# An adaLN transformer layer on one core: the projection steps' vector and scalar work placed anew, the last batch finished by token tile

## The chip, the cores and the metric

One core of a Trainium2 chip runs the whole kernel. The metric is the device time of one execution in microseconds (us), lower is better. A core has five engines that run side by side, each through its own list of instructions in order, and that wait for each other by semaphores: TensorE (PE, matrix products), VectorE (DVE), ScalarE (ACT), GpSimd (POOL) and SyncE (SP, which issues DMAs here).

## The reference

One layer over x of 16 batches, 256 tokens, 256 columns (in the code B, S, D), all in float32. Cut to what matters here:

```
mod = (silu(c) @ wmod).reshape(16, 6, 1, 256)
sa, ca, ga, sb, cb, gb = mod[:, 0] ... mod[:, 5]
ga, gb = sign * maximum(abs, 0.25)                 # of each
h = layernorm(x) * (1 + ca) + sa
q = rmsnorm(h @ wq_a.T, q_norm_w) @ wq_b.T         # 16 heads of 128 + 64 rotary
kv = h @ wkv_a.T                                   # 64 latent + 64 rotary
... causal attention over 256 tokens, softmax, @ wo.T
x = x + ga * attention
h = layernorm(x) * (1 + cb) + sb
... all 256 tokens of a batch are taken (top_k with K = 256):
processed = gelu(h @ w1 + b1) @ w2 + b2
out = x + gb * (h + processed * sigmoid(h @ router_weight + router_bias))
```

## The kernel before

All of x stays in SBUF. The program has three phases.

**Projection phase** (the first eighth of the time). Sixteen steps, one for each batch, software-pipelined over the engines. In its step `b` each engine does:

- DVE (loop at L1058): `normed(b+3)` subtracts the mean and scales by the reciprocal deviation of a later batch; `keep_k(b-2)` copies turned keys out of PSUM; `absorb(b-1)` computes low parts of folded weights; then some extra piece; last `rows(b)`, which scales batch b's projections by their rms and frees the PSUM banks for batch b+2.
- PE (L681): `turn_x(b+2)` (transposes), `project_x(b+1)` (the product with wq_a and wkv_a, L475; waits for `rows(b-1)`), `absorb(b)` (in eight steps a product that folds two weights: `head_queries` L506/L509 or `head_outputs` L517), `turn_q(b-1)` and `turn_k(b-1)` (L488 to L497).
- ACT (L1359): `modulated(b+2)`, `squares(b+1)` (sums for the rms, after the projection), `absorb(b)` (high parts), `keep_q(b-1)`, then an extra piece.
- POOL (L1552): `rms(b+1)` (a power to -0.5 of ACT's sums), `finish_keys(b)`.

The extra pieces are what the change moves. `statistics(i)` (L772, DVE) takes mean and variance of a group of x (GROUPS: batches 0, 1, 2 to 3, 4 to 7, 8 to 11, 12 to 15); POOL's `token_rstd(i)` makes the reciprocal deviation of it, and DVE's `shift(i)` waits for that. `pe_high(i)` (L1231, ACT) and `pe_low(i)` (L856, DVE) split the rotary query weights in four pieces into a high and a low part: pe_low(i) waits for pe_high(i), and both stand in step 10+i, on ACT behind that step's `squares` and on DVE ahead of its `rows`. `gate_sizes` and `gates` (L870, L880) compute the gates of all batches on 16 partitions; the SP queue stores them (`mod_out_done`) and loads them again by batch.

```
                if 10 <= b < 14:
                    pe_low(b - 10)
                rows(b)
```

A product of float32 accuracy is made of three products of high and low parts (`three`, L434).

**Attention phase**: 16 batches of 8 head pairs. `rotate(0, 0)` on DVE (L914) is its first piece, after PE's `queries(0, 0)`; the projection phase's last steps overlap it.

**Feed-forward phase**: for each batch PE runs `up` (h @ w1, in four groups of two blocks) and `down` (L716), ACT the gelus, DVE `split_act(b, g)` (L1038, the low part of each group's activations, `f_lo`). In `down` each group of two blocks does both token tiles before the next group. Then DVE's `mix` (L1116) adds b2 and combines with the router's weight and h, POOL's `finish` (L1572) multiplies by the gate and adds x, and SP stores the batch.

Of the kernel before, what the change touches and what calls it, by code (L numbers as in the profile page):

```python
# [26 lines left out]
F32 = mybir.dt.float32  # L27
# [4 lines left out]
P = 128  # L32
# [21 lines left out]
def adaln_layer(nc, x, q_norm_w, router_w, router_b, w1, b1, w2, b2, wmod, c_cols, wa_cols, wqn_rows, wqp_cols, wkv_rows,  # L54
# [3 lines left out]
    with ExitStack() as ctx:  # L58
# [143 lines left out]
        f_out = sb("f_out", [P, 2, NT * D])  # L202

# [95 lines left out]
        f_mixed = sem("f_mixed")  # L299
        f_gated = sem("f_gated")  # L300
# [42 lines left out]
        def _(sp):  # L343
            sp.dma_start(ident[:, :], ident_in).then_inc(ld_ident, 16)
# [77 lines left out]
            for b in range(B - 4, B):  # L422
                if b < B - 2:
                    next_g(b, b % 2)
                store(b, b % 2)
            for slot in range(2):
                sp.wait_ge(stored[slot], 16 * (B // 2))
# [3 lines left out]
        def _(pe):  # L431
# [284 lines left out]
            def down(b, slot, first=False, last=False):  # L716

                if not first:
                    pe.wait_ge(f_summed, b)
                for g in range(NF // 2):  # L720
                    if first:
                        pe.wait_ge(f_w, NF // 2 + g + 1)
                    pe.wait_ge(f_lo, (NF // 2) * b + g + 1)
                    for f in (2 * g, 2 * g + 1):
                        for t in range(NT):
                            a = slice(f * S + t * P, f * S + t * P + P)
                            done = three(bank[4 + t][:, 0:D], (act_hi[:, a], act_lo[:, a]),
                                         (w2_hi[:, f * D:f * D + D], w2_lo[:, f * D:f * D + D]), f == 0, f == NF - 1)
                    if g == 1 and not last:
                        turn_h(b + 1, 1 - slot)  # L730
                done.then_inc(f_down, 1)
# [6 lines left out]

            down(0, 0, first=True)
# [5 lines left out]
            down(B - 1, 1, last=True)  # L745
# [3 lines left out]
        def _(dve):  # L749
# [15 lines left out]

            dve.wait_ge(ld_c, 16)
# [276 lines left out]
            v.memset(q_lo1[KW1:P, :].bitcast(F32), 0.0)  # L1043
            statistics(0)
            statistics(1)
# [4 lines left out]
            v.tensor_scalar_add(mod_t[:, 2 * B:4 * B], bank[7][:, 2 * B:4 * B], 1.0).then_inc(mod_t_done, 1)  # L1050
            shift(1)
# [4 lines left out]
            statistics(3)  # L1056
            shift(3)
            for b in range(B):  # L1058
                if b in (5, 9):
                    shift(3 + b // 4)  # L1060
# [21 lines left out]
                if b == 2:  # L1082
                    gates()
# [48 lines left out]

            def products(b):
# [37 lines left out]
            mix(B - 1, 1)  # L1171
# [3 lines left out]
        def _(act):  # L1175
            a = nc.scalar.activation
            act.dma_start(c_t[:, :], c_cols).then_inc(ld_c, 16)
            act.dma_start(rope_tok[:, :, :], rope_tokens.rearrange("(t p) n -> p t n", p=P)).then_inc(ld_small, 16)
# [180 lines left out]
            for b in range(B - 1):  # L1359
# [7 lines left out]
                if 10 <= b < 14:  # L1367
                    pe_high(b - 10)
# [58 lines left out]
        def _(pool):  # L1427
# [121 lines left out]
            for i in range(4):  # L1549
                token_rstd(i)  # L1550
            rms(0)
            for b in range(B):  # L1552
                if b in (1, 2):
                    for n in range(2):
                        scale_kv(2 * (b - 1) + n)
                if b + 1 < B:
                    rms(b + 1)
# [5 lines left out]
                if b in (4, 8):  # L1563
                    token_rstd(3 + b // 4)
# [45 lines left out]
            finish(B - 1, 1, B // 2 - 1)  # L1610
# [50 lines left out]
```

## Time and profile before

| | |
|---|---|
| median of 3 runs | 914.45 us (913.12 to 915.25) |
| the profiled execution's own time | 911.62 us |
| its span (first to last instruction) | 910.1 us |
| PE busy | 864.9 us (95%) |
| weight loads of PE | 786.2 us (86%) |
| DVE busy | 629.9 us (69%) |
| ACT busy | 621.9 us (68%) |
| POOL busy | 678.5 us (75%) |
| on the chain that ended last | PE 85%, DVE 7%, POOL 3%, issue 3% |

A busy time is the sum over instructions, also of those off the path that sets the end. The chain that ended last is followed back from the last instruction to what released it each time; "issue" is time in which the engine waited for nothing that the profile shows. The shares are means over the three phases, which have different limits. The profile also gives TensorE's granted clock for a stretch, as a share of full speed (PEclk).

### The profile page before, as it was taken

The numbers are of one execution on the slowest core, as the hardware profiler recorded it, in microseconds if no ns is written. First come the engines' busy times: TensorE is split into PE (matmuls) and PEld (weight loads), VectorE is DVE, ScalarE is ACT, GpSimd is POOL, SyncE is SP. The second block draws the span as 40 slices with busy tenths as digits, with TensorE's granted clock in tenths as the row PEclk, the third lists the DMA queues.
The fourth block names the chain that finished last, engine by engine and source line by source line (L and its number), as shares of the span: only waits on it lengthen the run. The fifth ranks groups of instructions, "written<-read, shape, count | busy, mean of one in ns | idle before, by whom it ended". The sixth has DMA issues, their size and how long they took to land.

```text
span 910.1 us, 23968 instructions
## 1 busy us (share of the span) xinstructions
PE 864.9 (95%) x6856; PEld 786.2 (86%) x6856; DVE 629.9 (69%) x2708; ACT 621.9 (68%) x2108; POOL 678.5 (75%) x881
## 2 busy tenths in 40 slices
PE   5886699999999999999999999999998999999996
PEld 4664479999899989998999999998997999999996
DVE  5875466767667667676676766766777687777873
ACT  3574377878777777777777877777866555566563
POOL 2653488888888898888888888889888276667662
PEclk9999799999999999999999999999999999999999
DMA  9700100000000000000000000000003021112111
GB/s 314 240 1 1 40 1 2 8 0 6 6 0 6 0 6 6 0 6 6 0 6 0 6 6 0 6 0 6 6 1 111 14 58 58 55 53 53 47 43 39
DMA packets 20143, 27.63 MB, mean 30 GB/s; under 512 B 2224, under 2 KB 16304, under 8 KB 19600
## 3 DMA queue, kind: packets, MB, share of 16 engines
q1 hardware_dynamic: 19296, 27.08, 9.4%
q0 software_dynamic: 32, 0.03, 0.1%
q8 instruction: 14, 0.23, 0.1%
q10 hardware_dynamic: 784, 0.15, 0.1%
q14 instruction: 17, 0.14, 0.1%
HBM read 22.99 MB, written 4.26 MB: 30 GB/s over the span
## 4 chain that ended last, share of the span: by engine, by line
PE 85%; DVE 7%; POOL 3%; issue 3%; ACT 1%; DMA 1%; SPq 0%; DVEq 0%; POOLq 0%; ACTq 0%
PE bank L578 18%; PE bank L606 10%; PE bank L437 10%; PE bank L438 9%; PE bank L439 9%; PE bank L589 9%; PE bank L557 3%; PE bank L563 3%; PE bank L558 3%; PE bank L564 3%; PE bank L559 3%; PE bank L475 2%; DVE bn_raw L778 1%; POOL probs L1498 1%; DMA x_sb<-in_L_attn_hidden_states 1%
## 5 line engine op out<-in xcount | busy, mean ns | idle before, releaser
L1498 POOL TENSOR_TENSOR probs<-probs,row_inv 128x256 f32<-128x256 f32 (+1 forms) x256 | 210.0, 842 | 30.4 <-DVE row_inv L937 22.2
L1280 ACT ACTIVATE probs<-scored,row_min 128x128 f32<-128x128 f32 (+1 forms) x512 | 226.1, 445 | 1.2
L1290 ACT ACTIVATE pt<-bank 128x384 f32<-128x384 f32 x128 | 63.1, 493 | 117.7 <-PE bank L589 117.7
L909 DVE CUSTOM_DVE_ANT_0 scored<-bank,mask_pad 128x128 f32<-128x128 f32 x256 | 73.3, 286 | 99.4 <-issue 88.9
L1486 POOL TENSOR_TENSOR query<-pe_rot,pe_cos 64x256 f32<-64x256 f32 x128 | 92.8, 725 | 32.0 <-ACT query L1270 26.7
L578 PE MATMUL bank<-key_t,query 128*128 (+2 forms) x512 | 108.6, 335 | 1.6 <-POOL query L1488 1.5
L911 DVE CUSTOM_DVE_ANT_0 scored<-bank,mask_pad 128x256 f32<-128x256 f32 x256 | 107.4, 420 | 0.0
L589 PE MATMUL bank<-ident,probs 128*128 128x128 f32 x768 | 105.7, 274 | 1.6 <-DVE pt L930 1.0
L589 PEld LDWEIGHTS bank<-ident,probs 128*128 128x128 f32 x768 | 90.2, 141 | 17.8 <-POOL probs L1498 5.8
L578 PE MATMUL bank<-key_sw,query 128*128 (+2 forms) x512 | 104.7, 327 | 0.0
L1483 POOL TENSOR_TENSOR pe_rot<-pe_rot,rope 128x256 f32<-128x256 f32 x128 | 94.2, 736 | 9.9 <-DVE pe_rot L922 7.4
L1488 POOL TENSOR_TENSOR query<-pe_rot,pe_cos 64x256 f32<-64x256 f32 x128 | 93.8, 733 | 10.0
L1280 ACT ACTIVATION_READ_ACCUMULATOR probs<-scored,row_min 128x1 f32 x512 | 96.8, 189 | 0.0
L606 PE MATMUL bank<-pt,lat_now 128*64 128x256 f32 (+1 forms) x1024 | 90.3, 329 | 0.0
L921 DVE TENSOR_TENSOR pe_cos<-bank,rope 128x256 f32<-128x256 f32 x128 | 54.3, 424 | 51.6 <-PE bank L564 38.1
L557 PE MATMUL bank<-q_hi,wq_hi 128*128 128x256 f32 x256 | 83.5, 326 | 1.5 <-ACT query L1270 1.5
L606 PEld LDWEIGHTS bank<-pt,lat_now 128*64 128x64 f32 x1024 | 64.0, 137 | 22.8
L578 PEld LDWEIGHTS bank<-key_sw,query 128*128 128x128 f32 x512 | 77.3, 191 | 6.6
L578 PEld LDWEIGHTS bank<-key_t,query 128*128 128x128 f32 x512 | 67.5, 190 | 8.4 <-issue 5.3
L437 PE MATMUL bank<-wq_hl,act_hi 128*128 128x256 f32 x256 | 73.5, 287 | 1.1 <-DVE act_lo L1041 1.1
L1041 DVE TENSOR_TENSOR act_lo<-act_full,act_hi 128x512 fp32r<-128x512 f32 x64 | 59.3, 928 | 22.1 <-ACT act_full L1403 21.7
L437 PE MATMUL bank<-wout_hi,o_hi 128*128 128x256 f32 x256 | 72.6, 284 | 1.6 <-DVE o_lo L941 1.6
(155 smaller groups left out, 2689.9 us busy)
## 6 DMA issues: line engine op xcount, KB each, us to landing
mod_h<-mod_rows SPq DMA_DIRECT2D x16, 256.0 KB, 3.5
out_x<-f_out SPq DMA_DIRECT2D x16, 256.0 KB, 2.1
x_sb<-in_L_attn_hidden_states SPq DMA_DIRECT2D x3, 1024.0 KB, 15.5
mod_g<-mod_rows SPq DMA_DIRECT2D x16, 128.0 KB, 2.9
gate_a<-mod_rows SPq DMA_DIRECT2D x16, 128.0 KB, 2.9
qn_t<-in_L_ffn_w SPq DMA_DIRECT2D x2, 1024.0 KB, 6.8
wqn_nat<-in_wqn_rows SPq DMA_DIRECT2D x1, 1536.0 KB, 14.2
wmod_late<-in_L_wmod SPq DMA_DIRECT2D x1, 1024.0 KB, 11.6
```

The lines of the kernel that those rows point to most:

```text
L437: mm(out_ap, lh, rh, start=start, stop=False, **kw)
L438: mm(out_ap, ll, rh, start=False, stop=False, **kw)
L557: mm(dst[tile], wq_hi0[:, w[tile]], q_hi0[:, :], start=(tile == 0), stop=False, skip_group_check=True)
L578: last = mm(bank[1 + j][:, q0:q0 + n], query[:, p % 2, j * S + q0:j * S + q0 + P], key, start=(q0 == 0), stop=True, skip_group_check=True)
L589: last = nc.tensor.transpose(bank[3 + j][:, n * P:n * P + P], probs[:, p % 2, j, n * P:n * P + P], ident[:, :])
L606: last = mm(bank[5 + i // 2][64 * j:64 * j + 64, (i % 2) * S + S - n:(i % 2) * S + S], lat_now[:, k * KL:k * KL + KL], pt[:, i, j, c0:c0 + ...
L911: v.tensor_tensor_reduce(out=o[:, P:SCORE], in0=s[:, P:SCORE], in1=mask_pad[:, :], scale=-SCALE, scalar=3.0e38, op0=ALU.add, op1=ALU.min, ...
L1280: last = a(probs[:, p % 2, j, c], scored[:, p % 2, j, c], ACT.Exp, scale=-1.0, bias=row_min[:, p % 2, n:n + 1], accum_out=row_sum[:, p % 2 ...
L1483: g.tensor_tensor(pe_rot[:, p % 2, :], pe_rot[:, p % 2, :], rope[:, S:2 * S], ALU.mult).then_inc(pool_step, 1)
L1486: g.tensor_tensor(query[0:64, p % 2, S:2 * S], pe_rot[0:64, p % 2, :], pe_cos[0:64, p % 2, :], ALU.add).then_inc(pool_step, 1)
L1488: g.tensor_tensor(query[64:128, p % 2, 0:S], pe_rot[64:128, p % 2, :], pe_cos[64:128, p % 2, :], ALU.add).then_inc(a_query, 1)
L1498: last = g.tensor_tensor(part, part, inv[:, :, t:t + 1].broadcast_to([P, 2, n]), ALU.mult)
```

## The change

- In the opening, the load of x's first group is issued on ACT's queue behind c; SP issues wmod first, then ident. DVE's clearing of q_lo1 comes first, and `statistics(1)` stands behind `normed(0)` and the copy of the modulation columns.
- `statistics(3)` stands in step 0 ahead of `rows(0)`, with `shift(3)` in step 1; `statistics(4)` in steps 2 and 3 (was 3 and 4), `statistics(5)` in 6 and 7 (was 7 and 8). POOL's `token_rstd(3)` stands behind `rms(1)`, `token_rstd(4)` and `(5)` in steps 3 and 7 (was 4 and 8), and `scale_kv` behind `rms`.
- `pe_high(i)` stands in ACT's step 9+i; `pe_low(i)` stays in 10+i. `split_q(0, ...)` moves from steps 7 and 8 to 8 and 9.
- `gate_sizes` moves from step 2 to step 11, `gates` from 2 to 12, both behind `rows`.
- The last batch: PE runs all eight blocks for token tile 0 and then for tile 1 (`down_last`); POOL computes gate times h plus x early; DVE prepares gate times weight, and for each tile multiplies and adds once; SP stores each tile by itself.

```diff
@@ sync
-            sp.dma_start(ident[:, :], ident_in).then_inc(ld_ident, 16)
-            load_x(0)
             sp.dma_start(wmod_nat[:, :, :], mod_in[:, :, 0:2 * D]).then_inc(ld_mod, 16)
+            sp.dma_start(ident[:, :], ident_in).then_inc(ld_ident, 16)
...
+            for t in range(NT):
+                sp.wait_ge(f_done, B + t)
+                sp.dma_start(out_rows[:, (B - 1) * NT + t, :], f_out[:, 1, t * D:t * D + D]).then_inc(stored[1], 16)
@@ tensor
+            def down_last():
+                b = B - 1
+                pe.wait_ge(f_summed, b)
+                for t in range(NT):
+                    for f in range(NF):
+                        if t == 0:
+                            pe.wait_ge(f_lo, (NF // 2) * b + f // 2 + 1)
+                        a = slice(f * S + t * P, f * S + t * P + P)
+                        done = three(bank[4 + t][:, 0:D], (act_hi[:, a], act_lo[:, a]),
+                                     (w2_hi[:, f * D:f * D + D], w2_lo[:, f * D:f * D + D]), f == 0, f == NF - 1)
+                    done.then_inc(f_half, 1)
@@ vector
             statistics(0)
-            statistics(1)
             shift(0)
             normed(0)
...
+            statistics(1)
             shift(1)
             normed(1)
             statistics(2)
             shift(2)
             normed(2)
-            statistics(3)
-            shift(3)
             for b in range(B):
-                if b in (5, 9):
+                if b in (1, 5, 9):
                     shift(3 + b // 4)
...
-                if b == 2:
-                    gate_sizes()
-                if b in (3, 4):
-                    statistics(4, b - 3, 2)
-                if b in (7, 8):
-                    statistics(5, b - 7, 2)
-                    split_q(0, b - 7)
+                if b == 0:
+                    statistics(3)
+                if b in (2, 3):
+                    statistics(4, b - 2, 2)
+                if b in (6, 7):
+                    statistics(5, b - 6, 2)
+                if b in (8, 9):
+                    split_q(0, b - 8)
                 if 10 <= b < 14:
                     pe_low(b - 10)
                 rows(b)
-                if b == 2:
+                if b == 11:
+                    gate_sizes()
+                if b == 12:
                     gates()
...
+            def finish_last():
+                dve.wait_ge(f_tanh, B)
+                v.tensor_scalar(rout_w[:, 1, :], rout_t[:, 1, :], 1.0, 0.5, ALU.add, ALU.mult).then_inc(f_summed, 1)
+                dve.wait_ge(f_summed, B)
+                dve.wait_ge(ld_modg[1], 16 * (B // 2))
+                for t in range(NT):
+                    last = v.tensor_scalar(f_wg[:, t * D:t * D + D], mod_g[:, 1, :], rout_w[:, 1, t:t + 1], None, ALU.mult)
+                last.then_inc(f_weight, 1)
+                dve.wait_ge(f_weight, 1)
+                wide = b2_row[:, :].rearrange("p (a d) -> p a d", a=1).broadcast_to([P, NT, D])
+                v.tensor_tensor(f_bw[:, :].rearrange("p (t d) -> p t d", t=NT), f_wg[:, :].rearrange("p (t d) -> p t d", t=NT), wide,
+                                ALU.mult).then_inc(f_bias, 1)
+                dve.wait_ge(f_bias, 1)
+                dve.wait_ge(f_own, 1)
+                v.tensor_tensor(f_rest[:, :], f_bw[:, :], f_sum[:, :], ALU.add).then_inc(f_bias, 1)
+                dve.wait_ge(f_bias, 2)
+                dve.wait_ge(stored[1], 16 * (B // 2 - 1))
+                for t in range(NT):
+                    col = slice(t * D, t * D + D)
+                    dve.wait_ge(f_half, t + 1)
+                    v.tensor_tensor(f_mix[:, col], bank[4 + t][:, 0:D], f_wg[:, col], ALU.mult).then_inc(f_scaled_last, 1)
+                    dve.wait_ge(f_scaled_last, t + 1)
+                    v.tensor_tensor(f_out[:, 1, col], f_mix[:, col], f_rest[:, col], ALU.add).then_inc(f_done, 1)
@@ scalar
+            n0, n1 = GROUPS[0]
+            act.dma_start(x_sb[:, n0 * D:n1 * D].rearrange("p (n d) -> p n d", d=D),
+                          x.rearrange("b (t p) d -> p (b t) d", p=P)[:, n0:n1, :]).then_inc(ld_x[0], 16)
...
-                if 10 <= b < 14:
-                    pe_high(b - 10)
+                if 9 <= b < 13:
+                    pe_high(b - 9)
@@ gpsimd
-            finish(B - 1, 1, B // 2 - 1)
+            pool.wait_ge(ld_modg[1], 16 * (B // 2))
+            pool.wait_ge(f_summed, B - 1)
+            for t in range(NT):
+                last = g.tensor_tensor(f_gate[:, t * D:t * D + D], h2[:, 1, t * D:t * D + D], mod_g[:, 1, :], ALU.mult)
+            last.then_inc(f_gated, 1)
+            pool.wait_ge(f_gated, B)
+            pool.wait_ge(f_mixed, B - 1)
+            g.tensor_tensor(f_sum[:, :], f_gate[:, :], x_sb[:, (B - 1) * NT * D:B * NT * D], ALU.add).then_inc(f_own, 1)
```

On ScalarE (ACT), from the end of step 9 into step 10 (wout_hi and wq_hi are high parts, qn_t is `keep_q`, h_t is `modulated`, sq_junk is `squares`). Before:

```order
L1229 ACTIVATE wout_hi<-bank,kw_col 128x512
L1216 ACTIVATE qn_t<-bank 128x256
L1217 ACTIVATE qn_t<-bank 128x128
L1193 ACTIVATE h_t<-bank,mod_t 128x256 x2
L1206 ACTIVATE sq_junk,sumsq<-bank 128x192
```

The same place now:

```order
L1281 ACTIVATE wout_hi<-bank,kw_col 128x512
L1268 ACTIVATE qn_t<-bank 128x256
L1269 ACTIVATE qn_t<-bank 128x128
L1288 ACTIVATE wq_hi<-wqp_t,qw 128x4x128
L1245 ACTIVATE h_t<-bank,mod_t 128x256 x2
L1258 ACTIVATE sq_junk,sumsq<-bank 128x192
```

The first high part of the rotary weights (L1236 before, L1288 now) now stands ahead of step 10's `modulated` and `squares`; it stood behind them.

On VectorE (DVE), the end of step 12 and step 13 now (the same rows of `gates` stood in step 2 before):

```order
L854 TENSOR_TENSOR kr_sin<-bank,rope_tok 128x2x32
L906 TENSOR_SCALAR gate_abs<-gate_sign 16x512
L908 SCALAR_TENSOR_TENSOR mod_out<-gate_sign,gate_abs 16x256 x2
L910 TENSOR_SCALAR mod_out<-mod_nat 16x256
L911 COPY mod_out<-mod_nat 16x256
L862 COPY key_t<-bank 128x256
L886 SCALAR_TENSOR_TENSOR wq_hl<-wqp_t,qw,wq_hi 64x4x128
L849 TENSOR_TENSOR qn<-bank,rms_r 128x256
```

The gates' second half stands between `rows(12)` and `rows(13)`; the first half stands in the same way between `rows(11)` and `rows(12)`.

On VectorE at the program's end, behind the last `split_act`. Before:

```order
L1041 TENSOR_TENSOR act_lo<-act_full,act_hi 128x512 x4
L1122 TENSOR_TENSOR f_sum<-bank,b_row 128x256 x2
L1124 TENSOR_SCALAR rout_w<-rout_t 128x2
L1128 SCALAR_TENSOR_TENSOR f_mix<-f_sum,rout_w,h 128x256 x2
L58 UNCONDITIONAL_BRANCH
```

And now:

```order
L1065 TENSOR_TENSOR act_lo<-act_full,act_hi 128x512 x4
L1160 TENSOR_SCALAR rout_w<-rout_t 128x2
L1164 TENSOR_SCALAR f_wg<-mod_g,rout_w 128x256 x2
L1168 TENSOR_TENSOR f_bw<-f_wg,b_row 128x512
L1172 TENSOR_TENSOR f_rest<-f_bw,f_sum 128x512
L1178 TENSOR_TENSOR f_mix<-bank,f_wg 128x256
L1180 TENSOR_TENSOR f_out<-f_mix,f_rest 128x256
```

Five instructions (one of them L1164 twice) that need no result of `down` now stand ahead of the pair L1178 and L1180, which does and which comes a second time for the other token tile.

## Rows read from the trace of the kernel before

**Rows 1.** Busy time by stretch: window, length, PE, PEld, DVE, ACT, POOL, PEclk, DMA, GB/s

```profile
57.00:67.00 10.00, 9.67 (x63) 7.25 (x62) 9.44 (x35) 8.90 (x36) 4.73 (x13) 1.00 0.01 2
...
95.00:103.00 8.00, 5.41 (x13) 3.33 (x12) 1.76 (x6) 2.41 (x11) 1.73 (x4) 0.64 0.00 0
```

**Rows 2.** Waits, 33 to 112 us: who for whom, us in total, times, longest

```profile
DVE wq_hl L862 <- ACT wq_hl L1236: 9.6, 2, 6.3
...
DVE wq_lo L862 <- ACT wq_hi L1236: 8.4, 2, 4.3
...
DVE tok_shift L800 <- POOL tok_rstd L1445: 5.1, 2, 2.6
```

**Rows 3.** PE timeline: start, us, what; batches 3, 6, 7, 9, 11, 12, 15, then queries

```profile
30.95 2.32 PE L475 MATMUL bank<-wa_t,h_t 128*128 128x320 f32 x8
...
45.65 2.39 PE L475 MATMUL bank<-wa_t,h_t 128*128 128x320 f32 x8 [0.49 <-DVE kr_sin L830]
...
52.97 2.32 PE L475 MATMUL bank<-wa_t,h_t 128*128 128x320 f32 x8
...
61.57 2.32 PE L475 MATMUL bank<-wa_t,h_t 128*128 128x320 f32 x8
...
73.52 2.32 PE L475 MATMUL bank<-wa_t,h_t 128*128 128x320 f32 x8
...
80.75 3.83 PE L475 MATMUL bank<-wa_t,h_t 128*128 128x320 f32 x8 [2.77 <-DVE kr_sin L830]
...
103.41 3.90 PE L475 MATMUL bank<-wa_t,h_t 128*128 128x320 f32 x8 [3.00 <-DVE kr_sin L830]
106.64 0.88 PE L557 MATMUL bank<-q_hi,wq_hi 128*128 128x256 f32 x1
```

**Rows 4.** PE timeline: the products that fold weights, within their steps

```profile
59.52 1.08 PE L517 MATMUL bank<-qn_t,key_t 128*64 128x256 f32 x8
...
63.73 1.00 PE L506 MATMUL bank<-key_t,wqn_nat 128*128 128x64 f32 x8
...
65.27 0.44 PE L488 MATMUL bank<-ident,qn 128*128 128x128 f32 x2
```

**Rows 5.** DVE timeline around `rows(2)`, with the gates on both sides

```profile
31.76 0.77 DVE L875 TENSOR_SCALAR gate_sign<-mod_nat 16x256 f32<-16x256 f32 x1
...
33.43 0.62 DVE L825 TENSOR_TENSOR qn<-bank,rms_r 128x256 f32<-128x256 f32 x2
...
34.62 0.41 DVE L882 TENSOR_SCALAR gate_abs<-gate_sign 16x512 f32<-16x512 f32 x1
...
36.50 0.72 DVE L809 TENSOR_SCALAR xhat<-x_sb,tok_rstd,tok_shift 128x256 f32<-128x256 f32 x2
```

**Rows 6.** DVE timeline: `pe_low(1)` in step 11

```profile
86.33 0.75 DVE L862 SCALAR_TENSOR_TENSOR wq_lo<-wqp_t,qw,wq_hi 128x512 fp32r<-128x512 f32 x1 [4.08 <-ACT wq_hi L1236]
```

**Rows 7.** DVE timeline, opening: statistics(1) and the copy of the modulation columns

```profile
9.88 0.75 DVE L778 BATCH_NORM_STATS2 bn_raw<-x_sb 128x6 f32<-128x256 f32 x2 [1.88 <-DMA x_sb<-in_L_attn_hidden_states]
...
12.31 0.18 DVE L1049 COPY mod_t<-bank 128x32 f32<-128x32 f32 x1
```

**Rows 8.** Timeline of the last batches: PE's first and last product of `down`, DVE, POOL

```profile
896.79 0.28 PE L437 MATMUL bank<-wq_hl,act_hi 128*128 128x256 f32 x1
...
902.32 0.28 PE L439 MATMUL bank<-w_lo,act_hi 128*128 128x256 f32 x1
...
883.88 1.26 DVE L1041 TENSOR_TENSOR act_lo<-act_full,act_hi 128x512 fp32r<-128x512 f32 x1 [0.70 <-ACT act_full L1403]
...
898.71 0.69 DVE L1041 TENSOR_TENSOR act_lo<-act_full,act_hi 128x512 fp32r<-128x512 f32 x1 [0.77 <-ACT act_full L1403]
902.63 0.76 DVE L1122 TENSOR_TENSOR f_sum<-bank,b_row 128x256 f32<-128x256 f32 x2 [3.23 <-PE bank L439]
...
883.85 1.89 POOL L1579 TENSOR_TENSOR f_gate<-f_mix,mod_g 128x256 f32<-128x256 f32 x2
...
906.00 1.26 POOL L1582 TENSOR_TENSOR f_out<-f_gate,x_sb 128x512 f32<-128x512 f32 x1
```

More of the change, by code:

```diff
@@ L202, in adaln_layer @@
         f_out = sb("f_out", [P, 2, NT * D])
+        f_wg = sb("f_wg", [P, NT * D])
+        f_bw = sb("f_bw", [P, NT * D])
+        f_rest = sb("f_rest", [P, NT * D])
         ld_ident = sem("ld_ident")
@@ L299, in adaln_layer @@
         f_mixed = sem("f_mixed")
+        f_half = sem("f_half")
+        f_own = sem("f_own")
+        f_weight = sem("f_weight")
+        f_bias = sem("f_bias")
+        f_scaled_last = sem("f_scaled_last")
         f_gated = sem("f_gated")
@@ L421, in _ @@
             next_h(B - 3, 1)
-            for b in range(B - 4, B):
+            for b in range(B - 4, B - 1):
                 if b < B - 2:
@@ L425, in _ @@
                 store(b, b % 2)
-            for slot in range(2):
-                sp.wait_ge(stored[slot], 16 * (B // 2))
+            for t in range(NT):
+                sp.wait_ge(f_done, B + t)
+                sp.dma_start(out_rows[:, (B - 1) * NT + t, :], f_out[:, 1, t * D:t * D + D]).then_inc(stored[1], 16)
+            sp.wait_ge(stored[0], 16 * (B // 2))
+            sp.wait_ge(stored[1], 16 * (B // 2 - 1 + NT))
         @block.tensor
@@ L713, in _, with down @@
             leave(pe, "tensor")
-            def down(b, slot, first=False, last=False):
+            def down(b, slot, first=False):
                 if not first:
@@ L728, in down @@
                                          (w2_hi[:, f * D:f * D + D], w2_lo[:, f * D:f * D + D]), f == 0, f == NF - 1)
-                    if g == 1 and not last:
+                    if g == 1:
                         turn_h(b + 1, 1 - slot)
@@ L744, in _ @@
             up(B - 1)
-            down(B - 1, 1, last=True)
+            down_last()
         @block.vector
@@ L763, in carry_wait @@
                 v.memset(spare[:, carried[0]:carried[0] + 1], 0.0)
+            v.memset(q_lo1[KW1:P, :].bitcast(F32), 0.0)
             dve.wait_ge(ld_c, 16)
@@ L1170, in _ @@
             feed(B - 1, 1, last=True)
-            mix(B - 1, 1)
+            finish_last()
         @block.scalar
@@ L1548, in _ @@
             pool.sem_inc(gated_free, 1)
-            for i in range(4):
+            for i in range(3):
                 token_rstd(i)
@@ L1552, in _ @@
             for b in range(B):
+                if b + 1 < B:
+                    rms(b + 1)
                 if b in (1, 2):
@@ L1555, in _ @@
                         scale_kv(2 * (b - 1) + n)
-                if b + 1 < B:
-                    rms(b + 1)
+                if b == 0:
+                    token_rstd(3)
                 if b == B - 2:
@@ L1562, in _ @@
                 finish_keys(b)
-                if b in (4, 8):
-                    token_rstd(3 + b // 4)
+                if b in (3, 7):
+                    token_rstd(3 + (b + 1) // 4)
             attention(0, first=True)
```

1 line of the change is left out of this document (removed).

## The prediction

> **What bounds the kernel now.** Read the busy table by stretch first: attention and feed-forward keep TensorE full, and the change touches neither, but for the last batch. So the question is two stretches: the projection phase up to about 109 us, and what follows the last product. In the first, two windows differ: from 57 to 67 us TensorE is busy 9.67 of 10 us, from 95 to 103 us 5.41 of 8 at a granted clock of 0.64, with every other engine busy a third of the time or less [rows 1]. A phase in which nobody is busy waits in a circle. The list of waits names it: VectorE's low parts of the rotary weights wait 9.6 and 8.4 us, four times, for ScalarE's high parts, and its `shift` waits twice, 5.1 us, for GpSimd's reciprocal deviations [rows 2].
>
> The circle: in steps 10 to 13 `rows(b)` stands behind `pe_low`, which waits for `pe_high` of the same step, which stands on ScalarE behind `squares(b+1)`, which waits for batch b+1's projection; and the projection of batch b+2 waits for `rows(b)`. Two steps that should overlap run one after the other. TensorE's timeline shows it: batch 12 starts after a wait of 2.77 us for VectorE and takes 3.83 us where batch 9 took 2.32, and batch 15, three steps on, is the same, 3.00 of waiting and 3.90 [rows 3]. That is the lower of TensorE's two clocks (1.2 and 2.4 GHz), after a wait each time.
>
> **How long a step is without the circle.** From batch 7 to batch 9 TensorE never waits: 8.60 us for two steps, 4.30 each [rows 3]. Each holds a `head_outputs` of 1.08 us [rows 4], about 1.0 of it on the path, so a bare step is 3.3. A `head_queries` takes 1.54 us (63.73 to 65.27) [rows 4], so such a step is 4.8.
>
> **Projection phase, by stretches between starts of projections** [rows 3]:
> - Batch 3 to 6 took 14.70 us. VectorE had the gates there, on both sides of `rows(2)`: 31.76 to 33.43 is 1.67 us, 34.62 to 36.50 is 1.88 us, and between them `rows` is 1.19 [rows 5]. They leave, while one statistics half comes a step sooner, which the freed time covers. TensorE alone: 3.3 + 4.8 + 4.8 = 12.9. Saved 1.8.
> - 6 to 7 took 7.32: here `shift(4)` waited 2.6 of the 5.1 us [rows 2]. With the deviations made a step sooner, 4.8. Saved 2.5.
> - 7 to 9: nothing waited, nothing saved. The statistics moved here (two halves) have the place of others that left.
> - 9 to 11 took 11.95, with the second of those waits. TensorE alone 4.8 + 4.3 = 9.1. Saved 2.8. `split_q` is small and moved into steps with time to spare.
> - 11 to 12 took 7.23; now a step with `head_outputs`, 4.3. Saved 2.9.
> - 12 to 15 took 22.66, three steps of the circle. It opens: `pe_high` of the step before stands ahead of the `squares` that `rows(b)` needs anyway, so `pe_low` has its input. But now the gates are here. From `rows(11)` to `rows(12)` VectorE does 1.67 of gates, `normed` and `keep_k` (0.72 [rows 5] and about a third more, 1.0), `pe_low` 0.7 [rows 6] and `rows` 1.2: 4.5 us. From `rows(12)` to `rows(13)`: 1.88 + 0.3 + 0.7 + 1.2 = 4.1. `rows(11)` itself comes half a us before it is needed, so the three steps are 3.3, 4.0 and 4.1: 11.4. Saved 11.3. TensorE waits for VectorE about 0.7 and 1.3 us in them, which is new; before, in this place, its waits were 2.8 to 3.0.
> - Batch 15 and the first queries run at the higher clock: 2.32 for 3.90, and the first query product took 0.88 at 106.64 where the other clock halves it. Start to start 3.23 becomes 2.2, and the queries lose half a us. Saved 1.6.
> - The opening, up to batch 3. The trace does not show it in its new order. Against the change: `statistics(1)` began at 9.88, and now stands behind the copy that began at 12.31 [rows 7]: up to 2.6 us later, of which an earlier wmod gives some back, and of which TensorE's own queue hides some. For it: `statistics(3)` and the wait behind it no longer stand ahead of `normed(3)`. I bound it by a loss of 1.5 and a gain of 2.5, and take a gain of 1.0, since the gates' first half (1.67, rows 5) also leaves ahead of batch 4.
>
> Sum: 1.8 + 2.5 + 2.8 + 2.9 + 11.3 + 1.6 + 1.0 = 23.9 us.
>
> `statistics(1)` idled 1.88 us for x's second group, so DMA is late there [rows 7]. The Trainium skill (DMA: Bandwidth & Descriptors, "Issuing engines are not separate DMA queues") says that transfers of several issuing engines run on the same 16 DMA engines and interleave, so that a second queue saves issue time only. By it x's first group, now beside wmod, gains no bandwidth, and the opening would save perhaps 0.5, the sum here 23.4; the row fits it but doesn't prove it.
>
> The late gates: SP's store of them, and the loads behind, come at about 79 us instead of 36. The first reader waits at the attention's start, some 7 us later, so I cost it at nothing; if that cover went, each us late would be a us. x's first group on ScalarE's queue delays only that queue's small loads and the silu by one issue, under half a us, while TensorE still waits for wmod.
>
> **The tail.** `down` of the last batch runs from 896.79 to 902.6, 48 products of 0.12 us. After it came `f_sum` (902.63), `f_mix`, and GpSimd's two pieces, the last of which ended at 907.26 (906.00 + 1.26) [rows 8]. Now:
> - Tile 0 needs the fourth group's low part after 18 products, at 898.95. It began at 898.71 and took 0.69, so 899.4: a stall of 0.45.
> - GpSimd now does the last batch's gate work right then. At 883.88 the same operation took 1.26 us, with GpSimd's `f_gate` of 1.89 us beside it from 883.85 [rows 8]. So 900.0, a stall of 1.1. I take 1.1; the last product ends at 903.7.
> - Behind it: one pair on VectorE of 0.38 each (half of 0.76) and a semaphore, 0.9: 904.6. Against 907.26, saved 2.6. The five pieces that VectorE prepares are 0.16 + 2 x 0.38 + 2 x 0.69 and gaps, 2.6 us from 900.0, then tile 0's pair, done by 903.5: just ahead of tile 1. Ends: 1.8 if that is late by 0.8, 3.6 with no stall.
>
> The Trainium skill (SBUF — State Buffer, "SBUF: two separate sides") says that VectorE and GpSimd share a port pair by an exclusive lock, which a VectorE operation with two SBUF inputs also meets; it speaks against the early GpSimd work. The trace agrees, 1.26 against 0.69. By it the tail saves 2.6, and without it 3.2.
>
> **The sum**: 23.9 + 2.6 = 26.5 us. The profiled execution took 911.62, so it would take 885.1. The median of the runs is 914.45, 2.8 above it; I forecast the median, 914.45 - 26.5 = 888.0 us.
>
> **Rivals.**
> 1. *All engines near full.* From 57 to 67 us VectorE was busy 9.44 and ScalarE 8.90 of 10 us [rows 1]. Steps 9 and 10 now hold `pe_high` on ScalarE beside a weight's high part, and VectorE's extra work is packed tighter. If each of 15 steps costs 0.6 more than TensorE alone, 9 us of the gain go: 897.0. Against it: those busy times overlap at their ends, and TensorE did not wait from batch 7 to 9. Chance 0.12.
> 2. *The clock stays low at the end of the phase.* The new waits of 0.7 and 1.3 us, if the clock falls after them, cost 1.5 us a projection (3.83 less 2.32) and as much on the rest of the step: 3 us in four steps, 12 us: 900.0. For it: the clock fell there before. Against: after waits twice as long. Chance 0.06.
> 3. *Tail and opening give nothing*, because GpSimd and VectorE block each other and the first transfers compete: 3.6 us less, 891.6. Chance 0.08.
> 4. *Slower.* TensorE's first products now have a longer pause behind the first transposes, since `statistics(1)` is later [rows 7]. If the higher clock did not come for the whole phase, all of its work would take twice as long. From batch 3 on TensorE's own work is some 50 us, so the price is up to 50 against 26.5 saved: about 938. It decides from the point at which 26.5 us of work runs at 1.2 GHz that ran at 2.4. Against it: batch 3 ran in 2.32 us, and steps from there on leave fewer pauses than before. Chance 0.02, and 0.01 where it ends even.
>
> The forecast has the other 0.71, the likeliest. The range is 883 to 897: below, the opening at 2.5, the tail at 3.6 and a tighter step or two; above, rival 1 to its middle price, which leaves out part of it, rival 2 and rival 4. Faster by over 0.2% (1.8 us, about what a measurement of this kernel can tell from no change): 0.97, within it 0.01 (rival 4 where the clock comes late instead of never), slower 0.02 (the rest of it).
>
> **What would show it.** Right: the waits of the low parts for the high parts under 1 us in all; projections of batches 12 to 15 in 2.3 to 2.4 us each, with starts 3.3, 4.0 and 4.1 apart; the first `rotate` near 85 us instead of 109; waits of `shift` for GpSimd gone; at the end a stall of about 1 us after tile 0's 18th product, and the last VectorE piece 0.9 us after the last product. Wrong: projections of 3.8 us past batch 11, ScalarE or VectorE without idle time from step 9 to 13, attention's first piece held by the gates' store, or batch 3 later than 30.95.

## The result, and the profile after

The changed kernel took **885.92 us** in the median of 4 runs (885.44 to 886.73), the kernel before 914.81 in 4 runs beside it (913.12 to 915.25): a ratio of 0.9688, 95% interval 0.9672 to 0.9705. Forecast were 888.0 and a range of 883 to 897. Of the executions that were profiled, the one before took 911.62 us (span 910.1) and the one after 885.55 (span 884.0). So the profiles differ by 26.1 us, where the sum had 26.5; the medians differ by 28.9, of which more below.

The page of the changed kernel: busy times, granted clock in 40 slices, chain that ended last.

```profile
PE 857.7 (97%) x6856; PEld 782.2 (88%) x6856; DVE 633.5 (72%) x2712; ACT 621.0 (70%) x2108; POOL 678.4 (77%) x881
...
PEclk9999999999999999999999999999999999999999
...
PE 86%; DVE 5%; POOL 4%; issue 2%; ACT 1%; ACTq 0%; POOLq 0%; DVEq 0%
```

TensorE is 7.2 us less busy with the same products: these are products that no longer run at the lower clock. The busy table by stretch, with the columns of [rows 1]; 57 to 67 us as there, and 72 to 82 us, the same late steps that stood at 95 to 103:

```profile
57.00:67.00 10.00, 10.00 (x64) 7.47 (x63) 8.78 (x29) 8.24 (x31) 6.32 (x13) 1.00 0.01 2
72.00:82.00 10.00, 8.03 (x42) 5.86 (x41) 9.80 (x35) 7.47 (x34) 6.84 (x14) 1.00 0.05 8
```

Nobody was busy in the late steps before, at a clock of 0.64; now VectorE is full in them (9.80 of 10) and sets their length. The list of waits from 33 to 92 us has no low part that waits for a high part, where 18.0 us stood, and no `shift` that waits for GpSimd, where 5.1 us stood [rows 2]. What VectorE and TensorE still wait for there:

```profile
DVE key_t L862 <- PE bank L507: 5.3, 6, 1.5
...
DVE pe_cos L945 <- PE bank L574: 2.2, 1, 2.2
PE bank L485 <- DVE kr_sin L854: 1.9, 3, 1.4
```

TensorE's timeline, the projections of batches 3, 6, 7, 8, 9, 11 to 15 and the first product of the queries, the stretches of [rows 3]:

```profile
29.80 2.32 PE L485 MATMUL bank<-wa_t,h_t 128*128 128x320 f32 x8
...
42.82 2.32 PE L485 MATMUL bank<-wa_t,h_t 128*128 128x320 f32 x8
...
47.55 2.32 PE L485 MATMUL bank<-wa_t,h_t 128*128 128x320 f32 x8
...
51.85 2.32 PE L485 MATMUL bank<-wa_t,h_t 128*128 128x320 f32 x8
...
56.50 2.39 PE L485 MATMUL bank<-wa_t,h_t 128*128 128x320 f32 x8 [0.18 <-DVE kr_sin L854]
...
65.61 2.32 PE L485 MATMUL bank<-wa_t,h_t 128*128 128x320 f32 x8
...
69.91 2.32 PE L485 MATMUL bank<-wa_t,h_t 128*128 128x320 f32 x8
...
73.05 2.32 PE L485 MATMUL bank<-wa_t,h_t 128*128 128x320 f32 x8
...
77.17 2.39 PE L485 MATMUL bank<-wa_t,h_t 128*128 128x320 f32 x8 [0.35 <-DVE kr_sin L854]
...
81.48 2.39 PE L485 MATMUL bank<-wa_t,h_t 128*128 128x320 f32 x8 [1.38 <-DVE kr_sin L854]
...
83.47 0.52 PE L567 MATMUL bank<-q_hi,wq_hi 128*128 128x256 f32 x1
```

The queries begin at 83.47 where they began at 106.64: 23.2 us of the 26.1 are won there. `rotate`, the first piece of attention on VectorE, came at 85.16.

The opening [rows 7]: TensorE's first product, which waits for the silu instead of its weights, and the second transposes; VectorE's copy of the modulation columns and, behind it, `statistics(1)`, with no wait for x in front of it:

```profile
7.08 3.60 PE L460 MATMUL bank<-silu_t,wmod_nat 128*128 128x16 f32 x16 [7.08 <-DVE silu_t L794]
...
14.40 1.12 PE L472 MATMUL bank<-ident,xhat 128*128 128x128 f32 x4 [2.79 <-DVE xhat L833]
...
10.72 0.19 DVE L1071 COPY mod_t<-bank 128x32 f32<-128x32 f32 x1 [0.32 <-PE bank L460]
...
10.92 0.74 DVE L802 BATCH_NORM_STATS2 bn_raw<-x_sb 128x6 f32<-128x256 f32 x2
```

The tail [rows 8]: the first product of `down`, the one behind the stall and the last; VectorE's last low part and second pair; GpSimd's two pieces:

```profile
873.17 0.28 PE L447 MATMUL bank<-wq_hl,act_hi 128*128 128x256 f32 x1
...
876.87 0.38 PE L447 MATMUL bank<-wq_hl,act_hi 128*128 128x256 f32 x1 [1.42 <-DVE act_lo L1065]
...
880.38 0.28 PE L449 MATMUL bank<-w_lo,act_hi 128*128 128x256 f32 x1
...
875.08 1.73 DVE L1065 TENSOR_TENSOR act_lo<-act_full,act_hi 128x512 fp32r<-128x512 f32 x1 [0.77 <-ACT act_full L1455]
...
880.70 0.42 DVE L1178 TENSOR_TENSOR f_mix<-bank,f_wg 128x256 f32<-128x256 f32 x1 [0.79 <-PE bank L449]
881.16 0.43 DVE L1180 TENSOR_TENSOR f_out<-f_mix,f_rest 128x256 f32<-128x256 f32 x1
...
872.70 2.21 POOL L1667 TENSOR_TENSOR f_gate<-h,mod_g 128x256 f32<-128x256 f32 x2
874.99 1.27 POOL L1671 TENSOR_TENSOR f_sum<-f_gate,x_sb 128x512 f32<-128x512 f32 x1
```

From the start of the last `down` to the end of the span it was 910.1 - 896.79 = 13.3 us and is 884.0 - 873.17 = 10.8: 2.5 won, forecast 2.6. Between queries and `down` the two kernels are alike: 790.15 and 789.70 us.

### The profile page after: what moved, and what is told of

It is laid out like the page before. It is cut to its first block, busy times and chain, and to the rows that moved or that the text cites. A ratio compares the mean times of both kernels' runs of the same rounds, so it can differ in the third digit from the quotient of the medians.

```text
span 884.0 us, 23975 instructions
## 1 busy us (share of the span) xinstructions
PE 857.7 (97%) x6856; PEld 782.2 (88%) x6856; DVE 633.5 (72%) x2712; ACT 621.0 (70%) x2108; POOL 678.4 (77%) x881
## 4 chain that ended last, share of the span: by engine, by line
PE 86%; DVE 5%; POOL 4%; issue 2%; ACT 1%; ACTq 0%; POOLq 0%; DVEq 0%
PE bank L588 18%; PE bank L616 10%; PE bank L447 10%; PE bank L448 10%; PE bank L449 9%; PE bank L599 9%; PE bank L567 3%; PE bank L573 3%; PE bank L574 3%; PE bank L568 3%; PE bank L569 3%; PE bank L485 2%; POOL probs L1550 1%; POOL rms_r L1515 1%; PE bank L669 1%
```

## The experiments

In the expectations A is the theory that was thought the likeliest, the forecast's own wherever it has one. Eleven kernels ran, each beside runs of the kernel before. Experiments 1 to 4, 5 to 8 and 9 to 11 ran on three chips, on which the kernel before had medians of 915.11, 913.48 and 911.56 us. The changed kernel run again (the last experiment, on the third chip) had 886.54 us, 0.6 above its first median. So differences under 1 us between runs of different groups are not read as such, and a price below is given against both medians where that matters.

**1. The high parts back in their old steps.** The changed kernel with one condition undone.

```diff
-                if 9 <= b < 13:
-                    pe_high(b - 9)
+                if 10 <= b < 14:
+                    pe_high(b - 10)
```

> The changed kernel with pe_high back in ScalarE's steps 10 to 13. Theory A (the circle of pe_high, pe_low, rows, projection is the main term): batch 11 to batch 12 takes 7.2 us again and batch 12 to 15 some 22 us, with projections of 3.8 us; the gates hide in those waits; so 2.9 + 11.3 + 1.6 us come back: about 901.5 us. Theory B (the gain came mostly from the statistics and the gates that left the early steps, and the circle only showed it): under 5 us come back, about 889.

Measured: 902.23 us (900.32 to 903.91), 16.3 above the changed kernel. TensorE's timeline, batches 12 to 15:

```profile
72.99 4.61 PE L485 MATMUL bank<-wa_t,h_t 128*128 128x320 f32 x8 [2.77 <-DVE kr_sin L854]
...
81.55 3.61 PE L485 MATMUL bank<-wa_t,h_t 128*128 128x320 f32 x8 [2.15 <-DVE kr_sin L854]
...
89.22 4.08 PE L485 MATMUL bank<-wa_t,h_t 128*128 128x320 f32 x8 [2.61 <-DVE kr_sin L854]
...
97.23 4.61 PE L485 MATMUL bank<-wa_t,h_t 128*128 128x320 f32 x8 [3.38 <-DVE kr_sin L854]
```

A holds, and B's 889 us is excluded. The circle is back whole, with its waits and with products that take up to twice as long: from batch 11 at 65.75 to batch 15 it is 31.5 us against 15.9. Batch 12 to 15 took 24.2 us of it, where A said some 22: this profile has the slowest of the four runs, and its granted clock from 75 to 105 us is 0.70.

**2. That one condition alone**, put into the kernel before.

```diff
-                if 10 <= b < 14:
-                    pe_high(b - 10)
+                if 9 <= b < 13:
+                    pe_high(b - 9)
```

> The kernel before with only pe_high a step sooner. Theory A: with no gates in the late steps they run at TensorE's own pace, 3.3 us each: batch 11 to 12 saves 2.9, batch 12 to 15 22.7 - 9.9 = 12.8, the first queries 1.6: 17.3 us, about 897.5. Theory B: under 5 us, about 911. A third (C): the clock. The runs of the kernel before spread over 3.6 us and its profiled one was the fastest; if what spreads is how long TensorE's clock stays low behind the circle's waits, then this kernel's runs lie within 1.5 us of each other and its gain on the median is 1 to 3 us more than 17.3.

Measured: 894.72 us (893.88 to 895.99) against 915.11 of the kernel before beside it: 20.4 us, some 70% of the gain, from one index. The kernel before spread over 7.5 us in those seven runs (911.53 to 919.02), this one over 2.1. So A holds for the cause, and most of C: with the circle gone the runs lie closer together and the gain is 3.1 us over A's 17.3. C's own bounds were missed by a little (a spread of 2.1 for 1.5, a gain of 3.1 for 1 to 3), so the circle's low clock is most of what varied from run to run, not all of it. Between the two profiled executions the gain is 15.6 us (911.62 less 895.99). The other terms are missing here as they should be. The wait before batch 7 is still there, and this time the clock fell with it (window 45 to 57 us: 0.86, and 1.00 in the kernel before), so that the step took 8.85 us instead of 7.32:

```profile
45.94 2.39 PE L475 MATMUL bank<-wa_t,h_t 128*128 128x320 f32 x8 [0.49 <-DVE kr_sin L830]
50.60 1.43 PE L506 MATMUL bank<-key_t,wqn_nat 128*128 128x64 f32 x8 [2.27 <-issue]
...
54.79 2.32 PE L475 MATMUL bank<-wa_t,h_t 128*128 128x320 f32 x8
```

**3. The last batch as before** (`down`, `mix`, `finish` in place of `down_last`, `finish_last`; one store).

```diff
-            down_last()
+            down(B - 1, 1, last=True)
...
-            finish_last()
+            mix(B - 1, 1)
...
+            finish(B - 1, 1, B // 2 - 1)
```

> The changed kernel with the last batch finished as before. Theory A: the end of the last product comes 1.1 us sooner and three engines' pieces follow it, so the span is 2.6 us longer: 888.5 us. Rival: the split stores overlap so well that the tail was worth 4 us or more: 890.

Measured: 888.62 us (888.00 to 889.88), 2.7 above the changed kernel's first median and 2.1 above its second. In its own trace `down` begins at 875.06 and the span ends at 888.1, 13.0 us, 2.2 more than in the changed kernel. A holds; the tail is worth 2.1 to 2.7.

**4. The gates back in step 2.**

```diff
+                if b == 2:
+                    gate_sizes()
...
-                if b == 11:
-                    gate_sizes()
-                if b == 12:
-                    gates()
+                if b == 2:
+                    gates()
```

> The changed kernel with gate_sizes and gates back in step 2. Theory A: batch 5 starts 2.2 us later (VectorE 3.55 us more ahead of rows(3)), and batches 12 to 15 are 1.7 us closer together, since VectorE's waits of 0.35 and 1.38 us ahead of batches 14 and 15 go: net +0.4, 886.3 us, within noise. Rival (the gates' move is worth its 3.55 us): 889.

Measured: 888.94 us (887.11 to 890.41), 2.4 to 3.0 worse; A's net of 0.4 was wrong and the rival's number right, by another way than the rival's. The trace shows both halves of A and what it left out. Late, 2.2 us come back (batch 12 to 15 in 9.38 us for 11.57). Early, the gates cost 5.4 us up to batch 6 (48.36 for 42.82, less 0.17 from the opening), not 2.2:

```profile
34.70 2.39 PE L485 MATMUL bank<-wa_t,h_t 128*128 128x320 f32 x8 [1.43 <-DVE kr_sin L854]
...
41.86 4.08 PE L485 MATMUL bank<-wa_t,h_t 128*128 128x320 f32 x8 [2.19 <-DVE kr_sin L854]
```

Batch 5 came at 38.01 in the changed kernel. It is late by its wait of 2.19 us and by batch 4's of 1.43, and then its product runs 4.08 us instead of 2.39 and the step behind it 6.50 instead of 4.81: the clock from 30 to 50 us is 0.91 here. A price in waits alone leaves that out: of the 3.2 us by which A's 2.2 was too low, 1.4 are waits (3.6 in all) and the rest is the clock.

**5. The statistics back by one step.**

```diff
-                if b in (2, 3):
-                    statistics(4, b - 2, 2)
-                if b in (6, 7):
-                    statistics(5, b - 6, 2)
+                if b in (3, 4):
+                    statistics(4, b - 3, 2)
+                if b in (7, 8):
+                    statistics(5, b - 7, 2)
@@ gpsimd
-                if b in (3, 7):
-                    token_rstd(3 + (b + 1) // 4)
+                if b in (4, 8):
+                    token_rstd(3 + b // 4)
```

> The statistics of the chunks 4 and 5 and their token_rstd go back by one projection step (steps 3, 4 and 7, 8; GpSimd's in steps 4 and 8). Theory A (each such step's start is set by the statistics' deviations, as the sum had it: 2.5 us of step 6 to 7 and 2.8 us of step 9 to 11 came from them): PE waits for VectorE return in the middle of the phase, the median is near 890.7 us, a little over if a wait of 2 us also lowers the clock. Rival B (once the gates have left the early steps, VectorE is early enough for the old order): at most 0.5 us, 886 to 886.5, with no new wait of PE between batches 4 and 12.

Measured: 891.81 us (891.42 to 892.05), 5.3 to 5.9 worse. A holds: VectorE's `shift` waits 2.55 us for GpSimd's reciprocal deviations again, at 44.57 and at 66.89 us, as it did at 48.05 and 69.21 in the kernel before:

```profile
44.57 0.17 DVE L824 SCALAR_TENSOR_TENSOR tok_shift<-tok_mean,tok_rstd 128x8 f32<-128x8 f32 x1 [2.55 <-POOL tok_rstd L1497]
```

On TensorE both waits return, the first in step 6 and the second in step 10. The profile puts them down to "issue", but each product starts within 0.1 us of the end of the low part that VectorE makes behind its `shift` (46.72 and 69.30). Each is shown with the projection behind it; then the windows over the two:

```profile
46.82 1.08 PE L516 MATMUL bank<-key_t,wqn_nat 128*128 128x64 f32 x8 [2.26 <-issue]
...
50.65 2.75 PE L485 MATMUL bank<-wa_t,h_t 128*128 128x320 f32 x8
...
69.40 1.08 PE L527 MATMUL bank<-act_full,key_t 128*64 128x256 f32 x8 [2.52 <-issue]
...
71.45 2.32 PE L485 MATMUL bank<-wa_t,h_t 128*128 128x320 f32 x8
```

```profile
40.00:50.00 10.00, 7.74 (x52) 6.34 (x52) 5.94 (x26) 4.96 (x22) 5.97 (x11) 0.91 0.00 1
50.00:60.00 10.00, 10.00 (x57) 6.90 (x56) 7.98 (x27) 8.19 (x33) 3.06 (x7) 0.92 0.01 2
60.00:70.00 10.00, 7.48 (x47) 5.65 (x47) 6.93 (x27) 6.32 (x26) 6.22 (x12) 1.00 0.00 1
70.00:80.00 10.00, 10.00 (x62) 7.18 (x58) 9.79 (x34) 8.84 (x32) 4.26 (x10) 1.00 0.01 2
```

The step 6 to 7 took 8.48 us (42.17 to 50.65) and the step 10 to 11 took 6.96 (64.49 to 71.45), where the changed kernel has 4.73 and 4.30. A's two waits are 2.26 and 2.52 long. Behind the first the clock fell, behind the second, which is longer, it did not: that is the rest of the first step's 3.75 us. Batch 8 to 9 took 4.30 here (55.39 to 59.69) and 4.65 in the changed kernel; the step before it took 4.74 for 4.30, of which 0.43 is the slow projection of 2.75 us.

**6. x's first group back on SyncE's queue**, and the modulation's weights third on it.

```diff
@@ sync
-            sp.dma_start(wmod_nat[:, :, :], mod_in[:, :, 0:2 * D]).then_inc(ld_mod, 16)
             sp.dma_start(ident[:, :], ident_in).then_inc(ld_ident, 16)
+            load_x(0)
+            sp.dma_start(wmod_nat[:, :, :], mod_in[:, :, 0:2 * D]).then_inc(ld_mod, 16)
@@ scalar
-            act.dma_start(x_sb[:, n0 * D:n1 * D].rearrange("p (n d) -> p n d", d=D),
-                          x.rearrange("b (t p) d -> p (b t) d", p=P)[:, n0:n1, :]).then_inc(ld_x[0], 16)
```

> The first group of x goes back to SyncE's queue, the identity first and the modulation's weights behind it; ACT issues no load of x. Theory A (the weights of the modulation end the opening): PE's first product waits for their landing again, at 8.2 us in place of 7.1, the scale of the modulation and the first projection come 1.1 us later, the median is near 887.0. Rival B (only the issue times differ, and the opening is set by x and its statistics): 885.5 to 886.2. Rival C (ACT without the load reaches exp and silu earlier, and all comes sooner): 884.9.

Measured: 888.02 us (887.12 to 888.48), 1.5 to 2.1 worse. A holds in its mechanism; its price of 1.1 us was 0.4 to 1.0 too low. TensorE's first product waits for the weights again:

```profile
8.25 3.56 PE L461 MATMUL bank<-silu_t,wmod_nat 128*128 128x16 f32 x16 [8.25 <-DMA wmod_nat<-in_L_wmod]
```

That is 1.17 us after 7.08, and batch 3 comes 1.13 later (30.93 for 29.80). The weights, issued first, landed in 4.3 us (4.9 in the changed kernel run again); issued third, in 6.5.

**7. GpSimd's last sum held back** until VectorE's last low part is done.

```diff
             pool.wait_ge(f_mixed, B - 1)
+            pool.wait_ge(f_lo, (NF // 2) * B)
```

> The changed kernel with one wait added: GpSimd begins its last f_sum only when VectorE has ended the last act_lo. Theory A (act_lo took 1.73 us in place of 0.69 because GpSimd's f_sum ran beside it): it takes 0.69 us, the last products come about 1.0 us sooner, the span ends about 1.0 us sooner, the median is near 884.9. Rival B (the operation is slow for another reason, or the last tile's gate path, now 1 us later on GpSimd, ends the kernel): 885.9 to 886.9.

Measured: 885.14 us (884.81 to 885.82), 0.8 to 1.4 better. A holds. VectorE and GpSimd in this trace:

```profile
875.21 0.69 DVE L1065 TENSOR_TENSOR act_lo<-act_full,act_hi 128x512 fp32r<-128x512 f32 x1 [0.77 <-ACT act_full L1455]
...
876.02 1.66 DVE L1164 TENSOR_SCALAR f_wg<-mod_g,rout_w 128x256 f32<-128x256 f32 x2
...
879.96 0.41 DVE L1178 TENSOR_TENSOR f_mix<-bank,f_wg 128x256 f32<-128x256 f32 x1
...
876.07 1.45 POOL L1672 TENSOR_TENSOR f_sum<-f_gate,x_sb 128x512 f32<-128x512 f32 x1 [1.03 <-DVE act_lo L1065]
```

The low part is back at 0.69 us, and TensorE's stall shrank from 1.42 to 0.39. The collision moved to `f_wg`, 1.66 us where it took 0.62. VectorE had 0.79 us of cover there, its wait ahead of the last pair in the changed kernel, and now has none: the last pair starts at 879.96 with no wait, 0.2 us after the last product's end (879.76), where it started 0.04 after it. So this order gives back about 0.2 us of what it wins.

**8. The gates' work spread** over steps in which VectorE waits for TensorE. The two functions are cut into five parts for it, with the same operations (not shown).

```diff
+                if b in (5, 6):
+                    gate_sizes(b - 5)
+                if b in (9, 10, 11):
+                    gates(b - 9)
                 if b >= 2:
                     keep_k(b - 2)
...
-                if b == 11:
-                    gate_sizes()
-                if b == 12:
-                    gates()
```

> The changed kernel with the gates' work split: the sizes of one gate in step 5 and of the other in step 6, the rest in three parts in steps 9, 10 and 11, instead of all of it in steps 11 and 12. Theory A (PE's last two waits of the phase, 0.35 and 1.38 us, are VectorE's gates that have not been caught up with): both go and nothing waits earlier, the median is near 884.2. Rival B (the cover in the middle steps is thinner than it looks, since VectorE's waits there are for PE's own products): waits of 0.5 us or more come at batches 6 to 11, which may lower the clock as in the run with the gates early, 886 to 888.

Measured: 884.12 us (883.84 to 884.35), 1.8 to 2.4 better. A holds: from batch 11 to 15 it is 13.7 us (66.55 to 80.23) for 15.9, a wait of 0.20 is left before batch 15, and nothing new waits over 0.25.

**9 to 11. ACT's small loads behind its exponential; the three together; the changed kernel again.** Nine and ten have this edit, ten also those of seven and eight.

```diff
+            act.wait_ge(ld_c, 16)
+            a(exp_t[:, :], c_t[:, :], ACT.Exp, scale=-1.0).then_inc(exp_c, 1)
             act.dma_start(rope_tok[:, :, :], rope_tokens.rearrange("(t p) n -> p t n", p=P)).then_inc(ld_small, 16)
...
-            act.wait_ge(ld_c, 16)
-            a(exp_t[:, :], c_t[:, :], ACT.Exp, scale=-1.0).then_inc(exp_c, 1)
```

> The changed kernel with ACT's small loads (the rotary table, the norm weights) issued behind its exponential in place of before it. Theory A (with x on its queue ACT reaches exp only at 5.9 us, and PE's first product, at 7.1 us, waits for the silu that hangs on it, not for its weights, which landed earlier): silu comes 1.5 to 2 us sooner, PE's first product then waits for the landing of the modulation's weights near 5.5 us, the first projection comes up to 1 us sooner, the median is 884.9 to 885.5. Rival B (the statistics and the clock's rise set the first projections, whatever the first product does): 885.9.

> The changed kernel with late_sum's wait, spread's gates and exp_first's order together. If the three act at places that do not touch (opening, late steps, end): 0.8 + 1.8 + up to 1 us, so 882.3 to 883.3. Rival: the opening gives nothing, 883.3 to 883.8.

> The changed kernel itself, unaltered, as the measure for the others on this chip. 885.4 to 886.7 if the chips of the runs agree; a difference of 1 us or more from 885.9 would say that the small verdicts of the other runs hold only to that much.

Measured: 885.05 us (884.38 to 885.76), **882.10** (881.87 to 882.50) and 886.54 (885.45 to 887.11), on one chip. Against the kernel run again beside them the first won 1.5 and the three together 4.4, which is the best version of this study: 0.9658 of the kernel before, interval 0.9626 to 0.9690. It lies 0.2 us below A's range. The single gains come to 3.5 us against the changed kernel's first median and 5.3 against its second, the three together to 3.8 and 4.4: they add up as far as the medians can tell. The first product in experiment 9, in experiment 10 and in the kernel run again:

```profile
6.40 3.59 PE L460 MATMUL bank<-silu_t,wmod_nat 128*128 128x16 f32 x16 [6.40 <-DVE silu_t L794]
```

```profile
5.81 3.59 PE L460 MATMUL bank<-silu_t,wmod_nat 128*128 128x16 f32 x16 [5.81 <-DVE silu_t L794]
```

```profile
7.37 3.60 PE L460 MATMUL bank<-silu_t,wmod_nat 128*128 128x16 f32 x16 [7.37 <-DVE silu_t L794]
...
15.59 4.47 PE L485 MATMUL bank<-wa_t,h_t 128*128 128x320 f32 x8
...
30.95 2.32 PE L485 MATMUL bank<-wa_t,h_t 128*128 128x320 f32 x8
```

A's detail was off: the product still waits for the silu, whose exponential now waits 2.16 us for c to land and runs at 5.20 us, not for the weights.

## Why the prediction was right

Term by term, starts of projections in the changed kernel against [rows 3]:

| stretch | forecast saving | measured |
|---|---|---|
| opening, to batch 3 | 1.0 | 1.15 |
| batch 3 to 6 | 1.8 | 1.68 |
| 6 to 7 | 2.5 | 2.59 |
| 7 to 9 | 0 | -0.35 |
| 9 to 11 | 2.8 | 2.84 |
| 11 to 12 | 2.9 | 2.93 |
| 12 to 15 | 11.3 | 11.09 |
| batch 15 to the first `rotate` | 1.6 | 1.68 |
| tail | 2.6 | 2.5 |

- *The circle.* Right in cause and size. Experiment 1 closes it again by one index, experiment 2 opens it by the same index alone. The three steps behind it were forecast at 3.3, 4.0 and 4.1 us and took 3.14, 4.12 and 4.31, with new waits of 0.35 and 1.38 where 0.7 and 1.3 were expected, and VectorE as the engine that sets them. The 1.3 was not worked out: a step of 4.1 us less a bare one of 3.3 is 0.8, so that this wait came as written is luck; no term of the sum uses it. Experiment 8, which takes the gates out of these steps, brings them to 3.14, 3.13 and 3.11.
- *The statistics.* Right: experiment 5 brings both waits back. "7 to 9: nothing waited, nothing saved" was the one term with the wrong sign: the statistics moved a step sooner cost 0.35 us between batches 8 and 9, and in experiment 5, which moves them back, that step has its 4.30 us again.
- *The gates.* The early steps saved 1.68 for 1.8. What the sum had no term for is that an early wait can take the clock with it, which did not happen in the profile of before and did in experiment 4.
- *The late gates' store.* Costed at nothing, and nothing waits for it: the first `rotate` came at 85.16, forecast near 85, and no wait on its loads stands among those between 80 and 110 us.
- *The opening.* A gain of 1.15 against 1.0, but the agreement is partly luck: batch 3 began at 29.80 in this profile and at 30.95 in the same kernel run again, which is where it began before. Of the 1.15, 0.53 is a first projection that took 3.36 us where it took 3.89 (last section), 0.34 its earlier start and 0.28 what came behind it. `statistics(1)`, taken as up to 2.6 us later, began 1.0 later (10.92 for 9.88), without its wait of 1.88 us for x. Whether `statistics(3)` behind `normed(3)` wins anything, which the forecast gave as its reason, no run tries by itself. Experiments 6 and 9 say more of the loads. Where x's first group and the weights are issued is worth 1.2 us of the first product's start. Behind that the product hangs on the silu, and the change made the silu later: the exponential ran at 5.88 us where it ran at 4.78 before, and in experiment 6 at 4.72. So x's load on this queue makes the exponential some 1.1 us later, not "one issue, under half a us", and the condition "while TensorE still waits for wmod" was wrong too: TensorE no longer waits for wmod, and the delay is on the path. Experiment 9 took away another part of it, the four small loads that stood ahead of the exponential before as well, and won 1.5. The Trainium skill (DMA: Bandwidth & Descriptors, "Issuing engines are not separate DMA queues") has it that a second queue saves issue time only. Experiment 6 fits that: the wmod load landed in 4.3 us ahead of x and in 6.5 behind it, an effect of order, and no run here shows a gain in bandwidth from the second queue.
- *The tail.* The total was right by two errors that cancel. The stall was taken as 1.1 us, from a low part of 1.26 us beside GpSimd; this one took 1.73, and from its first product to its last `down` grew from 5.53 us to 7.21, by 1.7. The row it was taken from had two short GpSimd instructions beside it, of half of 1.89 us each, and here it is one of 1.27 us over both tiles. After the last VectorE or GpSimd piece the span went on for 2.8 us before (910.1 less 907.26) and 2.4 now (884.0 less 881.59), 0.4 that the sum had not counted. It is 2.4 to 2.5 us in all ten profiles whose last batch is stored by tile and 2.6 to 2.8 in the three with one store (2.6 in experiment 3), so the smaller last store goes with a shorter end; that it is the cause, and how much of the 0.4 is its own, wasn't tried. Experiment 7 shows that GpSimd is the cause. The Trainium skill (SBUF — State Buffer, "SBUF: two separate sides") describes an exclusive lock held for a whole instruction; the trace agrees: GpSimd's sum ends at 876.26, and 0.69 us after that would be 876.95, where the low part ended at 876.81.

That the forecast was 2.1 us too high comes from its last step, "the median of the runs is 914.45, 2.8 above it", taken over unchanged. That 2.8 was no property of the set-up but of the kernel before: in 27 more runs of it the time went from 909.38 to 919.02 us, and with it the mean granted clock (0.994 in the run of 909.38, 0.983 in that of 917.53). With the circle gone the spread is gone too: ten runs of the changed kernel lie between 885.44 and 887.11, at 0.999 to 1.0, and its median stands 0.4 above its profiled execution. Without the 2.8 the same sum gives 885.1 + 0.4, or 885.5. Rival 2 is refuted: waits of 0.35 and 1.38 us left the clock at full. So are rival 1 (TensorE is busy 10.00 of 10 from 57 to 67 us beside a VectorE at 8.78) and rival 3 (the tail alone gave 2.5). Rival 4 did not come.

## What to carry to other kernels

When no engine is busy in a phase and waits come back at every step, look for a circle: an instruction that stands one place too late behind another engine's work, which in turn waits for what stands behind it. Opening it can be one index, and alone was worth 20 us of 915 here. Price a wait of TensorE of the size seen here (2.2 us and more) with and without the clock behind it, and if the change removes a cause of varying clock, don't carry the old gap between median and profile over. Work moved off one engine's path should be spread over the steps where that engine waits, not put whole into one that looks early.

## What the runs showed that was not expected

- Whether a wait of some 2 us takes TensorE's clock down varies from run to run and from place to place. The wait before batch 7 was the same in the profile of before (7.32 us for the step) and in experiment 2 (8.85, clock 0.86). In experiment 5 the clock fell behind a wait of 2.26 us and stayed up behind one of 2.52 us. What decides it stays open.
- The rise at the start varies in the same way: the first projection took 3.36 us in the changed kernel's profile and 4.47 in the same kernel run again. Its start was 0.28 us later there and batch 3's 1.15, so some 0.9 us of difference between two runs of one program comes from this. In the eleven profiles with the changed opening or experiment 6's, batch 3 starts 10.8 to 11.2 us after the end of the first projection, which itself took 3.36 to 4.47 us. That it is the lower clock is read from the products' times alone: the profile's granted clock is 1.00 from 15 to 20 us in both runs. The Trainium skill (TensorE: Matmul & The Clock Gate, "Part 1: The HAM clock gate") says that the number of products that run at the lower clock at the start varies from run to run; the traces agree.
- VectorE's `f_wg`, which reads one tensor from SBUF and a column of weights, was slowed beside GpSimd's sum as the low part with two tensors was: 1.66 us for 0.62 (experiment 7).
